# Six transformer layers behind two attentions: eight filler products of TensorE removed at each norm, and the weighing's weight transfers cut into 256 KB pieces

## The edit

The eight products ahead of the norm's bias row are gone. The chunks loaded ahead in slots 1, 0, 4 and 5 and the two halves of the query weights are transferred in quarters of 256 KB, each a transfer of its own, two at each of the first eight sets and one at each of the last eight; the waits on the slots count four transfers in place of one. Two waits stand ahead of the rotary's second product on VectorE.

```diff
-        def load_ahead(c):
-            sp.dma_start(slot_raw[c].rearrange("p (t n) -> p t n", t=4), ahead[c]).then_inc(slot_loaded[c], 16)
+        def load_ahead(c, quarters=range(4)):
+            for t in quarters:
+                sp.dma_start(slot_raw[c][:, 512 * t:512 * t + 512], ahead[c][:, t]).then_inc(slot_loaded[c], 16)
+
+        def load_queries(i, quarters):
+            for t in quarters:
+                sp.dma_start(wq_sb[i][:, t], rows_in_tiles(wq)[:, t, 512 * i:512 * i + 512]).then_inc(queries_loaded, 16)
...
         sp.wait_ge(v_done, 4 * NC)
-        load_ahead(1)
-        load_ahead(0)
-        sp.wait_ge(s_done, NC)
-        for i in range(2):
-            sp.dma_start(wq_sb[i], rows_in_tiles(wq)[:, :, 512 * i:512 * i + 512]).then_inc(queries_loaded, 16)
-        sp.wait_ge(s_done, 2 * NC)
-        load_ahead(4)
-        sp.wait_ge(s_done, 3 * NC)
-        load_ahead(5)
+        for n in range(NC):
+            if n:
+                sp.wait_ge(s_done, n)
+            load_ahead((1, 0)[n // 2], (2 * n % 4, 2 * n % 4 + 1))
+        for n in range(NC):
+            sp.wait_ge(s_done, NC + n)
+            load_queries(n // 2, (2 * n % 4, 2 * n % 4 + 1))
+        for c in (4, 5):
+            for n in range(NC):
+                sp.wait_ge(s_done, (c - 2) * NC + n)
+                load_ahead(c, (n,))
         sp.wait_ge(s_done, 4 * NC)
         load_ahead(6)
...
             def turned_part(r):
+                dve.wait_ge(copied.sem, copied.at(l, r + 1))
+                dve.wait_ge(tabs_ready.sem, l + 1)
                 after(dve, rotated, l, r - 1)
...
-        def keep_clock(bank, n):
-
-            for _ in range(n):
-                nc.tensor.matmul(bank[:], ident16[:],
-                                 mask16[:, :].unsqueeze(1).to_broadcast([P, 4, P]), start=True, stop=True)
...
             run(ATTENTION_PE, do)
 
-            keep_clock(out_of("h0"), LN_CLOCK[0])
             bank_free(l, "g0")
             bias_row(out_of("g0")[:], l, 0, lambda rows: rows[:])
```

More of the change, by code:

```diff
@@ L458, in split_high @@
         def split_high(c, half):
-            act.wait_ge(slot_loaded[c], 16)
+            act.wait_ge(slot_loaded[c], 16 * 4)
             high_free(act, c)
@@ L911, in _ @@
         pe.wait_ge(weights_loaded, 16 * 7)
-        pe.wait_ge(queries_loaded, 32)
+        pe.wait_ge(queries_loaded, 16 * 8)
         keep_clock(WARM_A[1])
@@ L1004 @@
     3))
-LN_CLOCK = (8, 2, 2)
 def turns_of(steps):
@@ L1215, in dmas @@
         l, c = divmod(g, NCH)
+        if g < AHEAD:
+            return 4
         return (3 if CHUNKS[c] == ("w2", 2) else 1) * (2 if l + 1 == DEPTH and CHUNKS[c][0] == "w2" else 1)
```

## The computation

```python
x = x + cross_attention(layernorm(x), ctx)      # 16 heads of 32, 2048 keys
x = x + causal_attention(layernorm(x))          # 8 heads of 128, latents for keys and values
y = layernorm(x)
for i in range(6):
    # 16 heads of 64, normed q and k, rotary factors; Wqkv 512 x 3072, Wo 1024 x 512
    y = attn_layer(shift_tokens(y), Wqkv[i], q_scale[i], k_scale[i], Wo[i]) + y
    # ffn: own norm, then W1 512 x 2730, a * gelu(gate), W2 1365 x 512
    mu, var = mean(shift_tokens(y)), variance(shift_tokens(y))
    h = ((shift_tokens(y) - mu) / sqrt(var + 1e-5) * g + b) @ W1[i] + b1[i]
    a, gate = split(h, 2)
    y = (a * gelu(gate)) @ W2[i] + b2[i] + y
x = x + y
```

## Where the time went without the edit

| | |
|---|---|
| Three timed runs | 589.74, 590.82, 593.04 us; median 590.82 us |
| The profiled execution | 588.94 us |
| Span of its slowest core (core 2) | 587.1 us |
| TensorE, VectorE, ScalarE, GpSimd busy | 93%, 74%, 62%, 16% of the span |
| Share of TensorE in the chain that ended last | 54% |
| Mask products (L1683) in the layers | 48, 11.4 us busy |

### Its profile

How to read it: one execution, slowest core, us unless ns; L and a number is a source line. 1 busy time by engine, 2 the same in 40 slices (tenths; PEclk the granted TensorE clock), 3 DMA queues, 4 the chain that set the end, 5 groups by cost and what they waited for, 6 DMA issues and landing times.

```text
span 587.1 us, 11100 instructions; the slowest of 8 cores (577.9 to 587.1 us)
## 1 busy us (share of the span) xinstructions
PE 547.1 (93%) x4327; PEld 430.2 (73%) x4327; DVE 435.7 (74%) x638; ACT 365.0 (62%) x672; POOL 94.2 (16%) x114
## 2 busy tenths in 40 slices
PE   7999889799898989999899999999999999999998
PEld 4876458688576776887678776887768776887766
DVE  3367665467766887979699787979699796979691
ACT  4555335256362588856786588856886577757851
POOL 1334300000000520015000420005100330005010
PEclk9999997689999999999999999999999999999999
DMA  7532024322621899999669974899669974898000
GB/s 220 132 97 73 0 73 130 90 75 77 213 71 21 247 295 323 304 310 303 206 206 289 293 256 144 283 309 309 181 207 309 297 266 144 278 309 251 1 1 9
DMA packets 64814, 111.58 MB, mean 190 GB/s; under 512 B 5154, under 2 KB 17054, under 8 KB 64764
## 3 DMA queue, kind: packets, MB, share of 16 engines
q1 hardware_dynamic: 64764, 110.88, 61.5%
HBM read 110.74 MB, written 0.13 MB: 189 GB/s over the span
## 4 chain that ended last, share of the span: by engine, by line
PE 54%; DVE 9%; ACT 2%; issue 2%; POOL 1%; DMA 1%; SPq 0%; DVEq 0%; ACTq 0%; POOLq 0%
PE proj L1708 10%; PE proj L1715 10%; PE proj L1709 10%; PE proj L1695 9%; PE score L1695 4%; PE score L1797 2%; PE turnb L1805 2%; PE turnb L1781 2%; DVE chunk_low L1581 1%; DVE rowmax L1545 1%; PE turnb L1890 1%; PE turnb L1817 1%; DVE ring_raw_as L1581 1%; PE proj L1724 1%; ACT xt L1403 1%
## 5 line engine op out<-in xcount | busy, mean ns | idle before, releaser
L1581 DVE TENSOR_TENSOR ring_raw_as<-ring_raw,ring_hi 128x1024 fp32r<-128x1024 f32 (+1 forms) x82 | 90.5, 1153 | 1.2 <-ACT ring_hi L1380 1.2
L1380 ACT CAST ring_hi<-ring_raw 128x1024 fp32r<-128x1024 f32 (+1 forms) x82 | 76.7, 994 | 0.0
L1581 DVE TENSOR_TENSOR chunk_low<-chunk,ring_hi 128x1024 fp32r<-128x1024 f32 (+1 forms) x62 | 70.1, 1176 | 0.9 <-ACT ring_hi L1380 0.8
L1380 ACT CAST ring_hi<-chunk 128x1024 fp32r<-128x1024 f32 (+1 forms) x62 | 59.5, 1014 | 0.3 <-DMA chunk<-in_L_ffn_Wqkv_dram 0.3
L1708 PE MATMUL proj<-ring_hi,x_hi 128*128 128x512 f32 x144 | 59.2, 411 | 0.0
L1715 PE MATMUL proj<-ring_hi,x_lo 128*128 128x512 f32 x144 | 53.4, 391 | 0.0
L1357 ACT ACTIVATE prob<-score,negmax,rnorm 128x128 f32<-128x128 f32 x96 | 42.8, 469 | 13.0 <-DVE negmax L1553 13.0
L562 DVE TENSOR_REDUCE partmax<-score_a 128x4 f32<-128x2048 f32 x16 | 36.7, 2293 | 17.2 <-PE score_a L792 17.2
L1456 POOL TENSOR_SCALAR ss<-ss 128x8 f32<-128x8 f32 x24 | 10.9, 455 | 222.5 <-DVE ss L1529 222.5
L1708 PE MATMUL proj<-ring_hi,normed_hi 128*128 128x512 f32 (+1 forms) x120 | 44.0, 366 | 0.0
L1715 PE MATMUL proj<-ring_hi,normed_lo 128*128 128x512 f32 (+1 forms) x120 | 43.4, 362 | 0.0
(11 more groups left out here) (257 smaller groups left out, 1471.8 us busy)
## 6 DMA issues: line engine op xcount, KB each, us to landing
ring_raw<-in_L_ffn_Wqkv_dram SPq DMA_DIRECT2D x24, 1024.0 KB, 6.0
ring_raw<-in_L_ffn_W_dram SPq DMA_DIRECT2D x18, 1024.0 KB, 11.8
chunk<-in_L_ffn_W_dram SPq DMA_DIRECT2D x16, 1024.0 KB, 11.1
chunk<-in_L_ffn_Wqkv_dram SPq DMA_DIRECT2D x12, 1024.0 KB, 6.8
ring_raw<-in_L_ffn_Wo_dram SPq DMA_DIRECT2D x6, 1024.0 KB, 8.1
chunk<-in_L_ffn_Wo_dram SPq DMA_DIRECT2D x6, 1024.0 KB, 11.3
ring_raw<-in_L_ffn_W_dram SPq DMA_DIRECT2D x8, 684.0 KB, 12.0
chunk<-in_L_ffn_W_dram SPq DMA_DIRECT2D x4, 684.0 KB, 11.2
```

Source lines behind the costliest of these rows:

```text
L1380: nc.scalar.copy(high_slot(g)[at], raw[g % SLOTS][at]).then_inc(chunk_high.sem, 1)
L1581: nc.vector.tensor_tensor(low_part[g % SLOTS][at], raw[g % SLOTS][at], high_slot(g)[at].bitcast(F32), ALU.subtract).then_inc(chunk_low.sem, 1)
```

## Measured

The kernel now needs 1.3% more time.

| | before | after |
|---|---|---|
| Timed runs, us | 587.26 to 593.04 (5) | 595.97 to 611.63 (5) |
| Median, us | 590.82 | 597.72 |
| Ratio | | 1.0126, 95% interval 1.0074 to 1.0178 |

The kernel became slower by 1.26%, about 7.4 us (the medians lie 6.9 us apart). In the profiled execution after the change these are cores 2 to 5.

A forecast was written before the change was run, and what follows sets the result against it. TensorE, busy 93% of the span, was taken as the bound. About 3 to 4.5 us gained in the weighing, against likeliest about 1 us lost to the clock in the layers, led to 587.5 us, between 581 and 595.

The forecast's parts named there:

- The products lie wholly inside the wait for the normed rows: Layers' norms: the eight products take 1.90 us a layer; removing them saves nothing, the 0.7 us wait grows to about 2.3 us.
- A fall of the clock costs 1.7 us and comes in about every third layer at an unlucky core: Layers, TensorE's unfilled idle time: such falls take 3 us back at a die's unluckiest core; likeliest case about 1 us.
- a single stop of 3.1 us in another stage: Core 2, before one weighing product: TensorE stands 3.1 us, taken for instructions arriving late behind two 1 MB query-weight transfers.
- The case that the prediction named as the strongest on the other side: Layers: clock falls at every norm, 6 x 1.7 = 10 us less 4 us of gain, 597 us; slower overall given 0.26.
- Pieces of 256 KB leave stops of 0.7 us or less in the weighing: Weighing: query-weight transfers in 256 KB pieces, at most two a set, should cut stops like core 2's 3.1 us to this.
- So the program gains about 3 to 4.5 us: Weighing: core 2 would gain 9 us, but the slowest core counts, so the program gains only this.
- the half-clock stretch of one core: Core 2's weighing: clock at 0.50 from about 107.8 to 121.4 us, 13.6 us at half speed, up to 6.8 us lost.
- the two cores by which the gain was sized: Cores 0 and 7 (585.7 and 584.5 us): weighing stops of only 1.7 and 0.9 us, almost no such half-clock stretch.

## Afterwards

### Why the prediction missed

The main cause of the slowdown is the removal of the eight mask products. Without them TensorE stands idle for 2.4 us at each layer's norm, and its granted clock falls to 0.50 for 3.4 us just when the feed-forward products start: 1.64 us a layer, 9.8 us in six. With the products put back alone, all pieces kept, no norm had a fall, and the undisturbed cores (those without a long stretch at a clock of 0.81, which pairs of cores show in any of these kernels) took 581.0 us in place of 591.0 us; with the products alone taken out of the kernel before they took 591.5 us in place of 581.4 us.

**The products lie wholly inside the wait for the normed rows, so taking them out saves nothing by itself, and the wait grows to about 2.3 us.** Right. It measured 2.4 us in every layer, and the normed rows came no earlier.

**A fall of the clock costs 1.7 us and comes in about every third layer at an unlucky core; about 1 us is counted for it.** This is the step that failed. The size of one fall was right (1.7 us of work lost at half speed, 1.64 us measured in the layer's length), its frequency was not: 24 of 24 norms in the four undisturbed cores of the kernel after, 46 of 48 over all eight. It cost about 9.8 us in place of 1 us. For the frequency the prediction had only a single stop of 3.1 us in another stage, under another kind of products, where the clock fell some 2.2 us into the stop; it had no row of a norm without the products. Behind the 2.4 us of idle time TensorE had only 0.86 us of short transposes and then waited another 0.54 us. That this thin work counts like idle time fits the falls behind a wait of only 1.5 us (with four products in place of eight), but was not tried by itself; a wait of 2.4 us between full products of the feed-forward, at 239 us in core 2 of the kernel with the products in every other layer, brought a fall without it (granted clock 1.00 up to 239 us and 0.50 behind it). The case that the prediction named as the strongest on the other side, a fall in every layer, is what happened. That its 597 us is so near the 597.7 us measured is in part luck: it set 4 us of gain in the weighing against 10 us of loss, and no such gain came.

The Trainium skill, "TensorE: Matmul & The Clock Gate", section "What's actually happening", states that the throttled level is the default and that activity releases it, 1.2 GHz when idle and 2.4 GHz when busy. At the norms the trace agrees: 0.50 behind the idle time, from 290 to 293.3 us at the second norm of core 3, and 1.00 again behind dense products. In the weighing (the last stage of the cross attention) it does not: with the products put back, core 2 was busy for the whole of 90 to 106 us at 0.50. The measurement decides.

**Pieces of 256 KB leave stops of 0.7 us or less in the weighing.** Right: no stop was longer than 0.5 us, and 1.7 us a core on average became 0.1 us. That instructions come late behind the large transfers fits this, but only the stops' disappearance is shown.

**So the program gains about 3 to 4.5 us.** Wrong, and the second error. The sum gave the half-clock stretch of one core, at 107.8 to 121.4 us, to its 3.1 us stop. That link is borne out: such a late stretch stood in three of the four cores with a stop of 2.9 us or more, in none of the 12 others with whole transfers and in none of 16 with pieces. But it was a matter of few cores, and the sum left out the other stretch: all eight cores of the kernel before have one that begins at 87 to 92 us, ahead of those stops (6.8 us long in core 0 and 10.2 us in core 7, the two cores by which the gain was sized). With pieces that early stretch took 11.1 us a core in place of 6.6 us, so the time at half clock did not get shorter in all (8.7 us a core with whole transfers, 11.3 us with pieces). Undisturbed cores with all products took 581.0 us with pieces and 581.4 us without, a difference within its error of 0.7 us. So there was nothing to set against the 9.8 us of the layers but some 0.5 us.

**The sum as it came out.** 9.8 us from the layers less 0.4 to 0.7 us from the weighing is 9.1 to 9.4 us a core. The measured ratio of the slowest cores, 1.0126 (1.0074 to 1.0178), is 7.4 us (4.4 to 10.5 us) and holds it. Why its middle lies 2 us lower is not settled. What ends a half-clock stretch in the weighing, and hence why some cores have 3.4 us and others over 20 us of it, was not tried.

### What to carry to other kernels

Work whose result nobody reads can still be paid for: before removing filler that fits into a wait, look at the granted clock behind the place, and take the thin work around the gap into account. Half of the filler did not help here: four products in place of eight left the cores within 0.8 us of none at all; five to seven were not tried. And before a gain is counted for stretches at half clock, see in how many cores they stand, and which of them begin where no stop is.

### What the runs showed of the hardware that was not expected

- At the norms the clock falls behind the gap and not in it, in 23 of the 24 norms of cores 2 to 5 after the change. At the norm at 288 us of core 3 the granted clock was 1.00 through 2.4 us of idle time and 0.50 for the dense products from 290 to 293.3 us. In the weighing it fell inside a stop too: in core 2 of the kernel before at 107.8 us, with the stop from 105.7 to 108.8 us.
- An idle wait of 1.5 us, with 0.86 us of transposes and 0.54 us of waiting behind it, brought the fall in 24 of 24 norms of the undisturbed cores (36 of 40 of all norms at full clock); one of 0.7 us in the same place in none of 48. With the 2.4 us wait the fall is not certain either: 46 of 48 norms in the kernel after, 47 of 48 with the products alone taken out, and 14 of 18 in the kernel with products in every other layer.
- In the weighing dense strings of products of 32 rows or 32 columns hold TensorE busy for the whole of an 8 us window at a clock of 0.50 without bringing the clock back. Core 2 of the kernel with the products put back:
```profile
90.00:98.00 8.00, 8.00 (x136) 6.73 (x136) 4.29 (x4) 3.83 (x4) 0.00 (x0) 0.50 0.43 134
98.00:106.00 8.00, 8.00 (x137) 6.93 (x137) 4.01 (x4) 2.60 (x4) 0.00 (x0) 0.50 0.31 68
```
- The third level of the clock, 0.81, came in pairs of neighbouring cores and not always in whole dies. In the profiled execution with the products put back cores 0 and 1 had it and cores 2 and 3 of the same die did not. The Trainium skill, "TensorE: Matmul & The Clock Gate", section "Seeing it yourself", tells of a 13/16 level that a peak-current limit gives to the whole die. The level agrees with core 0 here:
```profile
120.00:124.00 4.00, 4.00 (x101) 3.54 (x105) 2.67 (x4) 2.45 (x4) 0.00 (x0) 0.81 0.28 77
```
That it holds for the whole die does not agree: core 3, of the same die and in the same execution, had a mean clock of 0.991. The measurement decides.
